# Layer-1 attention: three score steps ahead, a fourth A buffer, and side products moved to other steps

**Profile.** How to read it: one execution, slowest core, us unless ns; L and a number is a source line. 1 busy time by engine, 2 the same in 40 slices (tenths; PEclk the granted TensorE clock), 3 DMA queues, 4 the chain that set the end, 5 groups by cost and what they waited for, 6 DMA issues and landing times. The chain is left out here.

```text
span 4608.1 us, 70921 instructions; the slowest of 8 cores (4540.4 to 4608.1 us)
## 1 busy us (share of the span) xinstructions
PE 3859.2 (84%) x22970; PEld 1692.0 (37%) x22970; DVE 2298.3 (50%) x3904; ACT 2172.9 (47%) x2464; POOL 636.0 (14%) x801
## 2 busy tenths in 40 slices
PE   2888688989898988099468867786999999999999
PEld 1333233333333333044233323332444444444444
DVE  3555356565665554266666547551333333333333
ACT  2566377878787877011354535442222222222222
POOL 1000111211121211000434213530000000000000
PEclk8999799999999999599786989698999999999999
DMA  9777645565656562656511221014111111111100
GB/s 203 239 236 233 213 136 179 170 186 166 187 159 197 158 194 73 167 174 205 133 60 32 58 103 60 25 51 140 64 33 35 44 33 35 44 33 35 44 24 33
DMA packets 289177, 529.13 MB, mean 115 GB/s; under 512 B 102168, under 2 KB 193304, under 8 KB 273560
## 3 DMA queue, kind: packets, MB, share of 16 engines
q1 hardware_dynamic: 257080, 397.71, 28.1%
q0 software_dynamic: 31744, 126.89, 10.1%
HBM read 359.96 MB, written 178.20 MB: 117 GB/s over the span
## 5 line engine op out<-in xcount | busy, mean ns | idle before, releaser
L879 ACT ACTIVATE b_ex<-b_sc 128x1024 bf16<-128x1024 f32 x1024 | 994.9, 1023 | 246.6 <-PE b_sc L787 123.6
L809 PE MATMUL b_oo<-b_ex,b_v 128*128 128x512 bf16 (+3 forms) x2528 | 656.9, 347 | 85.4 <-DVE b_am L976 63.9
L1993 PE MATMUL g_pgu<-g_wg,g_xq 128*128 128x512 fp8e4 x2048 | 486.8, 381 | 28.3 <-DMA g_wu<-h_wu 24.3
L2094 DVE TENSOR_TENSOR g_gu<-g_pgu,g_sg 128x512 f32<-128x512 f32 x256 | 176.7, 691 | 651.0 <-PE g_pgu L1993 625.8
L1993 PE MATMUL g_pgu<-g_wu,g_xq 128*128 128x512 fp8e4 x2048 | 485.0, 380 | 0.0
L2055 ACT ACTIVATE g_sg<-g_pgu,g_sga 128x512 f32<-128x512 f32 x256 | 175.8, 687 | 636.4 <-PE g_pgu L1993 636.4
L2021 PE MATMUL g_pd<-g_wd,g_hT 128*128 128x512 fp8e4 x2048 | 449.3, 380 | 1.0 <-DVE g_hT L2072 1.0
L768 PE MATMUL b_sc<-b_q,b_k 64*128 64x512 bf16 (+3 forms) x2432 | 410.4, 355 | 32.6 <-DVE b_t L896 29.6
L624 POOL COPY b_strip<-b_ex 128x320 bf16<-128x320 bf16 (+2 forms) x352 | 192.2, 546 | 971.7 <-ACT b_ex L879 954.9
L2021 PEld LDWEIGHTS g_pd<-g_wd,g_hT 128*128 128x128 bf16 x2048 | 200.8, 98 | 244.3 <-issue 4.1
L1993 PEld LDWEIGHTS g_pgu<-g_wu,g_xq 128*128 128x128 bf16 x2048 | 200.8, 98 | 242.9 <-issue 2.4
(11 more groups left out here) (229 smaller groups left out, 5571.7 us busy)
## 6 DMA issues: line engine op xcount, KB each, us to landing
h_t<-b_rsb SPq DMA_DIRECT2D x32, 768.0 KB, 8.7
b_t<-h_t SPq DMA_DIRECT2D x32, 768.0 KB, 9.7
a_x<-x SPq DMA_DIRECT2D x32, 512.0 KB, 10.1
q_w<-wg POOLq DMA_DIRECT2D x16, 1024.0 KB, 7.4
h_qk<-a_qk SPq DMA_DIRECT2D x64, 256.0 KB, 5.1
h_v<-a_v SPq DMA_DIRECT2D x16, 1024.0 KB, 13.8
q_w<-wu POOLq DMA_DIRECT2D x16, 1024.0 KB, 6.7
q_w<-wd POOLq DMA_DIRECT2D x16, 1024.0 KB, 6.5
```

The source lines that it names most:

```text
L809: ins = pe.matmul(o_[:, a:b], tab[:, ci * 192 + 64 * h:ci * 192 + 64 * h + 128], ex[u % NA][:, h * 512 + a:h * 512 + b], start=(v % 16 == ...
L879: a.activation(ex[u % NA][:], sc[u % 2][:], AT.Exp, scale=0.125).then_inc(ex_ok, 1)
L1993: ins = pe.matmul(pgu[bank][:], xqT[G % 2][:, k * 512 + r * 128:k * 512 + (r + 1) * 128], w_[:, k * INNER + c * 512:k * INNER + (c + 1) * ...
L2094: v.tensor_tensor(gu[:, c * 512:(c + 1) * 512], pgu[(2 * n + 1) % 4][:], sg[n % 3][:], ALU.mult).then_inc(gu_ok, 1)
```

**Starting point.**

- time, median of 3 runs: 4608.06 us (4596.48 to 4781.89)
- profiled execution: its own time, span of its slowest core (core 7): 4609.59 us, 4608.1 us
- busy over the span: PE, DVE, ACT, POOL: 84%, 50%, 47%, 14%
- squares, L1778 (ACT), 256 of them: 180.1 us busy, from 2415.8 to 3140.7 us
- ScalarE idle before the squares, until scores of L1636 were there: 128.7 us
- mean granted TensorE clock, core 7: 0.916

**Task.**

```python
def _feature_map(x, gamma, beta):            # x: 16 features a head
    xn = (x - mu) * jax.lax.rsqrt(var + EPS_LN) * gamma + beta
    x2 = (xn[..., :, None] * xn[..., None, :]).reshape(*xn.shape[:-1], d * d)
    return x2 * d ** (-0.5)
...
def step(state, xs):
    att = jnp.einsum('bhik,bhjk->bhij', qb, kb)
    att = jnp.where(mask, att, 0.0)
    o = jnp.einsum('bhij,bhjv->bhiv', att, vb) + jnp.einsum('bhik,bhkv->bhiv', qb, state)
    state = state + jnp.einsum('bhck,bhcv->bhkv', kb, vb)
    return (state, o)
...
z = jnp.einsum('bthk,bthk->bth', q, jnp.cumsum(k, axis=1))[..., None]
return o / (z + EPS_Z)
...
return o.reshape(Bh, Th, H * HD) @ Wo.T
# layer 1
xn = _layernorm(x, axis=-1)
s = _L1_attn_ref(xn, L1_attn_Wq, L1_attn_Wk, L1_attn_Wv, L1_attn_Wo, L1_attn_gamma, L1_attn_beta)
g = _silu(_L1_ffn_ref(xn, L1_ffn_w_gate, L1_ffn_w_up, L1_ffn_w_down))
x = x + s * g
```

**Modification.** TensorE computes the scores three steps ahead of the product with V, where it was two. `A` gets a fourth buffer; `sc` keeps its two buffers, so the scores of step i+3 are written once step i+1 has been squared. The transposes of the queries go from step 3 to step 1, the first half of the output projection from step 1 to step 3, and its second half from step 5 to step 7 in the last four items. ScalarE and VectorE do their copies out of `oz` and `ov` one step later (steps 1 and 5 in place of 0 and 4), and the other copies and the making of the query features move to match. The tables that only layer 0 uses are put into a scope of their own that is closed after the attention of layer 0.

```diff
--- before.py
+++ after.py
@@ -38,6 +38,7 @@
     def __init__(self, nc, st):
         self.nc = nc
         self.st = st
+        self.layer0 = ExitStack()
         self.named = {}
         self.d = {}
 
@@ -118,27 +119,28 @@
 
     t = {}
     keep = lambda n, s, dt: t.setdefault(n, pr.sbuf(pr.st, "sb_" + n, s, dt))
+    early = lambda n, s, dt: t.setdefault(n, pr.sbuf(pr.layer0, "sb_" + n, s, dt))
     keep("ident", [128, 128], BF16)
-    keep("tmask", [128, 160], BF16)
-    keep("amask", [128, 160], BF16)
     keep("tri", [128, 128], BF16)
     keep("ltab", [128, 5], F32)
     keep("one64", [128, 64], BF16)
-    keep("rkd", [128, NREL], BF16)
-    keep("rvd", [2 * MR, 128], BF16)
-    keep("dva", [128, 128], BF16)
-    keep("dvb", [128, 128], BF16)
-    keep("bq", [128, NPAIR], F32)
-    keep("bk0", [128, NPAIR], F32)
-    keep("dk", [128, 1], F32)
     keep("cst", [128, 4], F32)
     keep("gam", [128, 16], F32)
     keep("bet", [128, 16], F32)
     keep("swm", [128, 4], F32)
     keep("sws", [128, 4], F32)
-    keep("wacc", [128, len(WITEM)], F32)
     keep("ls0", [128, NTILE], F32)
     keep("ls1", [128, NTILE], F32)
+    early("tmask", [128, 160], BF16)
+    early("amask", [128, 160], BF16)
+    early("rkd", [128, NREL], BF16)
+    early("rvd", [2 * MR, 128], BF16)
+    early("dva", [128, 128], BF16)
+    early("dvb", [128, 128], BF16)
+    early("wacc", [128, len(WITEM)], F32)
+    early("bq", [128, NPAIR], F32)
+    early("bk0", [128, NPAIR], F32)
+    early("dk", [128, 1], F32)
     return t
 
 
@@ -1471,12 +1473,11 @@
 
     x, y = [], []
     for n, (qt, g) in enumerate(ITEM):
-        if n >= OPLAG:
-            x.append(("op", n - OPLAG))
         if n + 1 < 16 and n + 1 >= 4:
             x.append(("tp", n + 1))
             y.append(("tp", n + 1))
         if n >= OPLAG:
+            x.append(("op", n - OPLAG))
             y.append(("op", n - OPLAG))
         if g == 2 and qt < 3:
             x.append(("tl", qt + 1))
@@ -1497,7 +1498,7 @@
     x0, y0 = sq * len(XS), sq * len(YS)
     i0, m0, b0, k0 = sq * 128, sq * 32, sq * 16, sq * 12
     with ExitStack() as ps:
-        A = [pr.sbuf(ps, f"f_a{i}_{sq}", [128, 1024], BF16) for i in range(3)]
+        A = [pr.sbuf(ps, f"f_a{i}_{sq}", [128, 1024], BF16) for i in range(4)]
         ev = [pr.sbuf(ps, f"f_ev{i}_{sq}", [128, 1024], F32) for i in range(2)]
         zs = [pr.sbuf(ps, f"f_zs{i}_{sq}", [128, 1024], F32) for i in range(2)]
         rz = [pr.sbuf(ps, f"f_rz{i}_{sq}", [128, 1024], F32) for i in range(2)]
@@ -1675,11 +1676,11 @@
                     for h in range(2):
                         r = 4 * g + 2 * hb + h
                         pe.matmul(ov[64 * h:64 * h + 64, j:512], v1[:, (ci * 16 + r) * VH:(ci * 16 + r) * VH + 64],
-                                  A[i % 3][:, h * 512 + j:(h + 1) * 512], start=first, stop=False,
+                                  A[i % 4][:, h * 512 + j:(h + 1) * 512], start=first, stop=False,
                                   skip_group_check=True, tile_position=(0, 64 * h))
                     for h in range(2):
                         ins = pe.matmul(oz[64 * h:64 * h + 64, j:512], t["one64"][:],
-                                        A[i % 3][:, h * 512 + j:(h + 1) * 512], start=first, stop=False,
+                                        A[i % 4][:, h * 512 + j:(h + 1) * 512], start=first, stop=False,
                                         skip_group_check=True, tile_position=(0, 64 * h))
                     ins.then_inc(av_ok, 1)
 
@@ -1747,17 +1748,18 @@
 
                 scores(0)
                 scores(1)
+                scores(2)
                 for n, (qt, g) in enumerate(ITEM):
                     for st in range(8):
                         i = 8 * n + st
-                        if i + 2 < 128:
-                            scores(i + 2)
+                        if i + 3 < 128:
+                            scores(i + 3)
                         values(i)
-                        if st == 1 and n >= OPLAG:
+                        if st == 1 and 4 <= n + 1 < 16:
+                            flips(n + 1)
+                        if st == 3 and n >= OPLAG:
                             outproj(n - OPLAG, 0)
-                        if st == 3 and 4 <= n + 1 < 16:
-                            flips(n + 1)
-                        if st == 5 and n >= OPLAG:
+                        if st == (5 if n < 12 else 7) and n >= OPLAG:
                             outproj(n - OPLAG, 1)
                         if st == 5 and g == 2 and qt < 3:
                             flip_low(qt + 1)
@@ -1773,9 +1775,9 @@
                     c = i % 4
                     j = c * 128
                     a.wait_ge(sc_ok, i0 + i + 1)
-                    if i >= 3:
-                        a.wait_ge(av_ok, i0 + i - 2)
-                    a.activation(A[i % 3][:].rearrange("p (r c) -> p r c", c=512)[:, :, j:512],
+                    if i >= 4:
+                        a.wait_ge(av_ok, i0 + i - 3)
+                    a.activation(A[i % 4][:].rearrange("p (r c) -> p r c", c=512)[:, :, j:512],
                                  sc[i % 2][:].rearrange("p (r c) -> p r c", c=512)[:, :, j:512], AT.Square,
                                  scale=0.5).then_inc(sq_ok, 1)
 
@@ -1800,18 +1802,21 @@
                     for st in range(8):
                         i = 8 * n + st
                         square(i)
-                        if st == 0 and n >= 1:
+                        if st == 1 and n >= 1:
                             sums(2 * n - 1)
-                        if st == 3 and n >= OPLAG:
-                            out_half(n - OPLAG, 0)
-                        if st == 4:
-                            sums(2 * n)
-                        if st == 5 and 4 <= n + 1 < 16:
+                        if st == 1 and 12 < n:
+                            out_half(n - 1 - OPLAG, 1)
+                        if st == 3 and 4 <= n + 1 < 16:
                             a.wait_ge(y_ok, y0 + y_at["tp", n + 1] + 1)
                             a.copy(qT[(n + 1) % 2][:, 1024:2048], Yb[:, 0:1024]).then_inc(y_ev, 1)
-                        if st == 7 and n >= OPLAG:
+                        if st == 5:
+                            sums(2 * n)
+                            if n >= OPLAG:
+                                out_half(n - OPLAG, 0)
+                        if st == 7 and OPLAG <= n < 12:
                             out_half(n - OPLAG, 1)
                 sums(31)
+                out_half(15 - OPLAG, 1)
                 for tile in range(16 - OPLAG, 16):
                     out_half(tile, 0)
                     out_half(tile, 1)
@@ -1822,7 +1827,7 @@
 
                 def mask(i):
                     j = (i % 4) * 128
-                    half = A[i % 3][:].rearrange("p (r c) -> p r c", c=512)[:, :, j:j + 128]
+                    half = A[i % 4][:].rearrange("p (r c) -> p r c", c=512)[:, :, j:j + 128]
                     v.wait_ge(sq_ok, i0 + i + 1)
                     v.tensor_tensor(half, half, tri, ALU.mult).then_inc(mk_ok, 1)
 
@@ -1885,20 +1890,20 @@
                 for n, (qt, g) in enumerate(ITEM):
                     for st in range(8):
                         i = 8 * n + st
-                        if st == 0 and n >= 1:
+                        if st == 1 and n >= 1:
                             evac(2 * n - 1)
-                        if st == 4:
+                        if st == 5:
                             evac(2 * n)
                         mask(i)
-                        if st == 0 and n >= 1 and n - 1 < 12:
+                        if st == 1 and n >= 1 and n - 1 < 12:
                             state(n - 1)
-                        if st == 4 and 4 <= n + 1 < 16:
+                        if st == 3 and 4 <= n + 1 < 16:
                             v.wait_ge(x_ok, x0 + x_at["tp", n + 1] + 1)
                             v.tensor_copy(qT[(n + 1) % 2][:, 0:1024], Xb[:, 0:1024]).then_inc(x_ev, 1)
-                        if st == 6 and g == 2 and qt < 3:
+                        if st == 7 and g == 2 and qt < 3:
                             low(qt + 1)
-                        if st in (1, 2, 5, 6) and 4 <= n + 2 < 16:
-                            queries(n + 2, (1, 2, 5, 6).index(st))
+                        if st in (0, 2, 4, 6) and 4 <= n + 2 < 16:
+                            queries(n + 2, st // 2)
                         if st == 6 and n >= 1:
                             inverse(n - 1)
                 evac(31)
@@ -2126,6 +2131,7 @@
     t = constants(pr)
     phase_qkv(pr, t)
     phase_attn(pr, t)
+    pr.layer0.close()
     pr.release("b_")
     phase_gate(pr, t)
     phase_lin(pr, t)
```

**Effect.** Change in run time: +0.83%.

The changed kernel takes 4647.16 us (median of 6 runs, 4636.43 to 4716.42) against 4609.07 us, a ratio of 1.0083 with a 95% interval of 1.0049 to 1.0117: 38 us slower. In some executions of every kernel here the cores of one die ran at a lower granted clock; the ratios leave those out, and where a profile fell into one the text says which cores it uses.

A forecast was written before the change was run, and what follows sets the result against it. TensorE was taken to set the pace of both sequences. From 4608 us, 20 us net of waits (30 saved, 10 added) and 16 us of clock were subtracted: 4572 us, between 4528 and 4610.

The forecast's parts named there:

- Where the change acts: Both sequences of the stage: TensorE sets their pace, busy 25.80 of 30 us, and loses 53 us there to waits.
- The price of the new wait for the square: TensorE ahead of values(i), now waiting for the square of step i+1: 5 us more a sequence, 10 in all.
- The way to the other side: ScalarE's extra copies delay the square of step i+1, TensorE stands still: 0.2 us a step, 4639 us; no own chance given.
- 51 us for the square: Slower case's loss at TensorE behind the scores of i+3: 0.2 us for each of 256 steps.
- 20 us of net saving: TensorE's waits in both sequences: 30 us saved on mask and bank copies, less 10 us for the square.
- The waits on mask and bank: TensorE's waits for the mask and the copy out of ov, both sequences: 30 of 53 us saved.
- the forecast gain on the mask: TensorE's mask wait ahead of the product with V: most of 39 us should go, the masked A having a whole step.
- the two terms: TensorE's waits in both sequences: 30 us saved on mask and bank, against 10 us more for the square.
- The clock: Higher granted clock one 30 us stretch earlier in each sequence through shorter waits: near 8 us each, 16 us for both.

**Why the prediction was wrong.**

The forecast was 4572 us (4528 to 4610), 37 us faster; it came out at 4647 us, 38 us slower.

**The main cause.** ScalarE squares scores and also copies side products out of the banks X and Y, in one fixed order. The change made the scores one step earlier but left three of these copies (the transposed queries and both halves of the output projection) where they now come one square too early. ScalarE waits at the copy for a side product of TensorE while scores lie ready behind it; the square comes late, its score buffer stays full, and TensorE, which has only two such buffers, stops ahead of the next scores. TensorE's waits for a square rose from 9.3 to 43.6 us over the two sequences. With these three copies alone moved one step later the kernel is level with the one before (ratio 1.0002, interval 0.9976 to 1.0029, where the change had 1.0083), those waits are 11.1 us, and the two sequences take 470.7 us in place of 517.7. Counted by the scores that TensorE stood ahead of, 22.8 of the 43.6 us lie where the square behind the transposed queries' copy holds the buffer, and 12.7 us where the square behind the second half of the projection does; with the three copies moved both are 0. Behind the first half TensorE never stood for a square. Whether the two copies alone need to move was not run.

**Where the change acts: right.** TensorE sets the pace of the two sequences, and 37.4 of the 38 us were lost there.

**The price of the new wait for the square: the step that failed.** The prediction took the old wait of 4.6 us a sequence and added 5 us for each, 10 us in all; the runs showed 34.3 us more. The old figure belonged to an order in which each copy stood behind the last square that could be made. Whether a new place is as good had to be read from ScalarE's list against TensorE's, not from the old wait. The way to the other side that the prediction named (ScalarE's extra copies delay the square, and TensorE stands still behind the scores of step i+3, at 0.2 us a step, 4639 us) is near to what happened, at 34.3 / 256 = 0.13 us a step. But the change adds no copy: it was their order. That 4639 us lies so near the measured 4647 is partly luck: its 51 us for the square and its 20 us of net saving were both too large.

**The waits on mask and bank: wrong by 26 us.** The prediction saved 30 us of 53. TensorE's waits at the banks did fall, from 19.0 to 12.3 us (4.6 of the 19.0 were for the copy of the transposed queries), but the mask waits went from 37.6 to 40.3 us: together 4 us less. VectorE makes four products for the state tables, now between the masks of steps 1 and 2. The timeline of the kernel before (core 7) has them like this:

```profile
2489.74 0.35 DVE L1866 TENSOR_SCALAR f_sT<-f_S,sb_ltab 128x256 bf16<-128x256 f32 x1
...
2490.01 0.35 DVE L1868 TENSOR_SCALAR f_sT<-f_S,sb_ltab 128x256 bf16<-128x256 f32 x1
...
2490.28 0.41 DVE L1871 TENSOR_TENSOR f_sLT<-f_SL,sb_ltab 32x256 bf16<-32x256 f32 x1
...
2490.61 0.41 DVE L1873 TENSOR_TENSOR f_sLT<-f_SL,sb_ltab 32x256 bf16<-32x256 f32 x1
```

and that of the changed kernel (core 3) like this:

```profile
2524.12 2.54 POOL L1573 TENSOR_TENSOR f_o<-f_ev,f_rz 128x512 bf16<-128x512 f32 x2 [13.43 <-DMA f_rz<-h_rz]
...
2524.28 1.25 DVE L1871 TENSOR_SCALAR f_sT<-f_S,sb_ltab 128x256 bf16<-128x256 f32 x1
...
2525.46 1.35 DVE L1873 TENSOR_SCALAR f_sT<-f_S,sb_ltab 128x256 bf16<-128x256 f32 x1
...
2526.82 1.27 DVE L1876 TENSOR_TENSOR f_sLT<-f_SL,sb_ltab 32x256 bf16<-32x256 f32 x1
...
2528.02 1.25 DVE L1878 TENSOR_TENSOR f_sLT<-f_SL,sb_ltab 32x256 bf16<-32x256 f32 x1
...
2529.30 1.02 DVE L1832 TENSOR_TENSOR f_a<-f_a,sb_tri 128x256 bf16<-128x256 bf16 x1
...
2530.47 0.43 PE L1678 MATMUL f_ov<-f_a,e_v 128*64 128x256 bf16 x2 [3.06 <-DVE f_a L1832]
```

Here they take over 1.2 us each beside GpSimd in place of 0.35 to 0.41, and the mask comes behind them; the mean over all of them went from 0.43 to 0.75 us. With the four products spread over four steps the mask waits fell to 13.9 us, so it is shown that their standing together ahead of one mask made it late. What GpSimd adds to that was not tested by itself: spread, the products still took 0.72 us each. And the kernel still had a ratio of 1.0109 (1.0067 to 1.0152), since TensorE then stood for the square instead (58.3 us). So the forecast gain on the mask could not be had with ScalarE's copies where they were: the late square takes it. A kernel with both the copies moved and the products spread was not run, so whether the change could have been faster than the kernel before stays open. The prediction added the two terms as if they were independent.

**The clock: wrong by 23 us.** The prediction gave back 16 us for one stretch of 30 us in each sequence at the higher level. TensorE's busy time grew by 6.9 us instead, with a mean granted clock in the sequences of 0.784 where it was 0.795. The second 30 us of the slowest core's first sequence ran at 0.56. This term rested on shorter waits, and TensorE's waits for squares, masks and banks grew from 66 to 96 us. But shorter waits did not bring the higher level either: with the three copies moved, and waits of 61 us, the clock was 0.794 and TensorE's busy time 5.3 us under that before, while the kernel before with the same copies one step earlier had 0.815 with waits of 86 us. So no run here shows the gain of 16 us, and what sets the time of the rise stays open.

**The sum.** 24 us too little for the square, 26 us too much saved for mask and bank, 23 us for the clock: 73 of the 75 us between forecast and result.

**Not the main cause.** The new steps of the side products: with scores two steps ahead, the side products in their new steps and the copies out of `ov` and `oz` back in their old ones, the kernel is level with before (1.0008, 0.9968 to 1.0048); in its profiled execution the sequences are 9.4 us longer, so a small cost of these steps is not ruled out. The look-ahead alone, all else in its old place, is far worse than the change (1.0251, 1.0192 to 1.031; 86.9 us of waits for squares): so moves had to come with it, and three of them fell one step short.

**What to carry to other kernels.**

When one engine is made to run a step further ahead, the place of every wait in the other engines' fixed lists has to be found anew: write down, for each copy of a side product, which square or mask is ready when it begins to wait, and put the copy behind the last of these. A wait row of the old order prices only the old order. And where two waits guard the same pipeline, removing one can be worth nothing while the other still ends last: here 26 us less at the mask gave no time back.

**What the runs showed of the hardware.**

VectorE's products into the state tables took 0.35 and 0.41 us when GpSimd was quiet and 1.25 to 1.35 us while it worked; on core 3 of the changed kernel the four take 40.1 us in the first sequence (6.7 + 10.8 + 13.0 + 9.6), on core 7 of the kernel before 20.2 us (4.6 + 4.9 + 5.8 + 4.9). The Trainium skill, page "SBUF — State Buffer", section "SBUF: two separate sides", says that some VectorE operations and GpSimd's operations take one port pair in turn, each for the whole instruction; the 1.25 us beside a running GpSimd product (2.54 us for two of them) agrees. Over all eight cores and both sequences, 7.9 of a core's 96 such products overlap GpSimd's work before and 56.5 after the change. Those that overlap take 0.96 and 1.02 us on average, those that don't 0.38 us in both kernels and never over 0.43 us. So moving VectorE's operations by a single step raised their mean duration from 0.43 to 0.75 us.
